# An attention and mixture-of-experts kernel: router exponential on Pool, probability copies one group ahead, another bank for two expert outputs, an earlier output product

**Profiler page.** One profiled execution on the slowest core, in us unless ns is written; L12 is line 12 of the kernel. 1 busy time (PEld: TensorE's weight loads), 2 busy tenths in 40 slices (PEclk: granted clock), 3 DMA queues, 4 the chain that ended last, 5 costly groups with the idle time before them and its releaser, 6 DMA issues.

```text
span 362.3 us, 7268 instructions
## 1 busy us (share of the span) xinstructions
PE 329.9 (91%) x2372; PEld 254.2 (70%) x2388; DVE 202.9 (56%) x606; ACT 197.8 (55%) x697; POOL 116.4 (32%) x171
## 2 busy tenths in 40 slices
PE   7999999999999879898898998989998798989886
PEld 6457866567797657587586786657777686767776
DVE  1621243625244774847649568586764876663553
ACT  1222123154553646457587596695857669867241
POOL 2060200012122134334644646567144534230100
PEclk9999999999999999999999999999999999999999
DMA  4995560620006011313141131230402223000000
GB/s 132 312 344 171 176 180 1 153 60 0 2 4 230 0 28 51 73 57 69 24 99 30 32 90 25 60 66 29 95 0 75 36 70 58 0 17 0 14 4 16
DMA packets 47657, 26.12 MB, mean 72 GB/s; under 512 B 22788, under 2 KB 44164, under 8 KB 47492
## 3 DMA queue, kind: packets, MB, share of 16 engines
q1 hardware_dynamic: 47188, 25.58, 26.0%
q10 hardware_dynamic: 432, 0.08, 0.1%
HBM read 21.97 MB, written 3.67 MB: 71 GB/s over the span
## 4 chain that ended last, share of the span: by engine, by line
PE 64%; DVE 16%; ACT 11%; issue 6%; DMA 1%; SPq 0%; DVEq 0%; ACTq 0%
PE bank L585 7%; PE bank L569 6%; PE bank L720 6%; PE bank L489 6%; PE bank L507 6%; PE bank L738 5%; PE bank L597 4%; PE bank L621 4%; PE bank L519 4%; PE bank L493 4%; PE bank L572 3%; DVE negmax L1076 3%; ACT prob L881 3%; DVE k L1092 2%; DVE sT L1155 2%
## 5 line engine op out<-in xcount | busy, mean ns | idle before, releaser
L1076 DVE TENSOR_REDUCE negmax<-bank 128x4 f32<-128x512 f32 x64 | 44.1, 688 | 37.8 <-PE bank L585 24.2
L412 POOL TENSOR_TENSOR prob<-prob,rinv 128x512 f32<-128x512 f32 x32 | 33.3, 1041 | 93.4 <-DVE rinv L1082 93.3
L881 ACT ACTIVATE prob<-bank,negmax 128x128 f32<-128x128 f32 x128 | 45.0, 364 | 25.5 <-DVE negmax L1076 25.5
L890 ACT ACTIVATE probT<-bank 128x512 f32<-128x512 f32 x64 | 37.9, 599 | 3.4 <-PE bank L597 3.3
L738 PE MATMUL bank<-hid_all,xTw 128*128 128x128 f32 x256 | 35.3, 282 | 2.0 <-ACT xTw L909 1.1
L585 PE MATMUL bank<-k,q 128*128 128x256 f32 x128 | 34.1, 388 | 2.9 <-ACT prob L881 2.8
L738 PEld LDWEIGHTS bank<-hid_all,xTw 128*128 128x128 f32 x256 | 31.7, 191 | 6.1 <-issue 3.7
L909 ACT ACTIVATE xTw<-bank 128x512 f32<-128x512 f32 x32 | 18.9, 597 | 27.5 <-PE bank L720 24.0
L720 PE MATMUL bank<-sT,hid_all 128*128 128x256 f32 x128 | 32.5, 388 | 0.3 <-ACT xTw L909 0.3
L990 DVE TENSOR_SCALAR hid_all<-bank 128x512 f32<-128x512 f32 x20 | 13.7, 691 | 32.1 <-PE bank L489 18.0
L1155 DVE SCALAR_TENSOR_TENSOR sT<-bank,wtok,sT 128x128 f32<-128x128 f32 x64 | 19.4, 344 | 15.8 <-PE bank L738 15.7
(11 more groups left out here) (151 smaller groups left out, 662.9 us busy)
## 6 DMA issues: line engine op xcount, KB each, us to landing
ew<-in_L_cond_expert_wi SPq DMA_DIRECT2D x8, 512.0 KB, 3.9
ew<-in_L_cond_expert_wo SPq DMA_DIRECT2D x8, 512.0 KB, 5.1
k_dram<-pieces SPq DMA_DIRECT2D x24, 96.0 KB, 1.7
ew<-q_dram SPq DMA_DIRECT2D x24, 96.0 KB
ew<-k_dram SPq DMA_DIRECT2D x24, 96.0 KB
hid_all<-in_L_ffn_w SPq DMA_DIRECT2D x1, 1024.0 KB, 5.0
sw<-in_L_cond_share_wi SPq DMA_DIRECT2D x3, 256.0 KB, 4.5
sw<-in_L_cond_share_wo SPq DMA_DIRECT2D x3, 256.0 KB, 5.4
```

What stands on the lines that cost most here:

```text
L412: g.tensor_tensor(part, part, rinv[t][b % 2][:, heads].unsqueeze(2).broadcast_to([P, HG, P]), ALU.mult).then_inc(norm_done[t], 1)
L881: last = a_(prob[t][b % 2][:, head, :], shown, ACT.Exp, bias=negmax[t][b % 2][:, head:head + 1], accum_out=rowsum[t][b % 2][:, head:head + 1])
L890: a_(probT[t][m % 2][:, :, :], b_probT[t][:, :], ACT.Copy).then_inc(pT_done[t], 1)
L1076: v.tensor_reduce(negmax[t][b % 2][:, g * HG:(g + 1) * HG], shown[:, :].rearrange("p (h k) -> p h k", h=HG), AX.X, ALU.max, negate=True).t ...
```

**Old kernel.**

- time, median of 3 runs: 366.31 us (363.94 to 366.42)
- time of the profiled execution: 364.36 us
- its span: 362.3 us
- TensorE (PE) busy: 329.9 us, 91%
- VectorE (DVE) busy: 202.9 us, 56%
- ScalarE (ACT) busy: 197.8 us, 55%
- GpSimd (POOL) busy: 116.4 us, 32%
- chain that ended last: PE 64%, DVE 16%, ACT 11%, issue 6%
- granted TensorE clock: 1.0 of full speed

**Task.**

```python
def _L0_ffn_ref(x, ln1_w, c_attn_w, c_proj_w, ln2_w, router_w, w1, w2):
    def attention(x, c_attn_w, c_proj_w):      # 16 heads of width 8, causal
        ...
        att = jax.nn.softmax(att, axis=-1)
        y = jnp.einsum('bhqk,bhkd->bhqd', att, v)
        y = y.transpose(0, 2, 1, 3).reshape(b, t, c)
        return y @ c_proj_w

    def moe_mlp(x, router_w, w1, w2):          # 8 experts, the best 2 of a token
        router_logits = xf @ router_w
        probs = jax.nn.softmax(router_logits.astype(jnp.float32), axis=-1)
        rw, sel = jax.lax.top_k(probs, K)
        rw = rw / rw.sum(axis=-1, keepdims=True)
        h = jax.nn.gelu(jnp.einsum('nc,ecf->enf', xf, w1e), approximate=False)
        y_all = jnp.einsum('enf,efc->nec', h, w2e)
        ...
    x = x + attention(layernorm(x, ln1_w), c_attn_w, c_proj_w)
    x = x + moe_mlp(layernorm(x, ln2_w), router_w, w1, w2)
    return x

x = x + _L0_attn_ref(_L0_cond_ref(x, itok_B_0_2, ...), ...)
x = x + _L0_ffn_ref(_L0_cond2_ref(x, itok_B_0_8, ...), ...)
```

**Modification.** The router's exponential leaves ScalarE and becomes a power with base e on Pool. In steps 9 to 12 ScalarE copies the transposed probabilities of group g+1 before the exponentials of group g. In steps where the first attention has no scores left, VectorE does the adapter's first norm after the row maximum of the second attention. `moe_out` of units 5 and 7 writes bank 6 (`b_out1`) instead of bank 0. The last entry's output product and second norm come before `moe_out` of unit 20, and two waits are changed to allow it. `euler` is a 128 x 1 tile of e, set at the start.

```diff
@@ -264,7 +266,7 @@
             return b_score[1 if m < both_from else m % 2]
 
         def moe_bank(k):
-            return b_proj if k < NE else (b_proj, b_adapt)[k % 2]
+            return b_proj if k < 4 or k % 2 == 0 else b_out1 if k < NE else b_adapt
 
         n_units = NE * (B // GM)
 
...
@@ -388,6 +390,7 @@
             g.tensor_copy(ident_bf[:, :], ident[:, :]).then_inc(const_done, 1)
             g.memset(ones[:, :], 1.0).then_inc(const_done, 1)
             g.memset(minus_half[:, :], -0.5).then_inc(const_done, 1)
+            g.memset(euler[:, :], math.e).then_inc(const_done, 1)
             link(g.memset(causal[:, :, :], 0.0))
             g.affine_select(out=causal[:, :, :], in_=causal[:, :, :], compare_op=ALU.is_ge, fill=NEG, base=0,
                             pattern=[[0, HG], [-1, P]], channel_multiplier=1).then_inc(const_done, 1)
...
@@ -428,8 +431,14 @@
                 g.tensor_copy(pieces[a % 2][:, 2 * NP:3 * NP - 1, :],
                               pieces[a % 2][:, NP:2 * NP - 1, :]).then_inc(split_done, 1)
 
+            def router_exp(grp):
+                part = slice(grp * GM, (grp + 1) * GM)
+                pool.wait_ge(r_shift, grp + 1)
+                g.tensor_tensor(r_c[:, part, :], euler[:, :].unsqueeze(2).broadcast_to([P, GM, NE]), r_a[:, part, :],
+                                ALU.pow).then_inc(r_exp, 1)
+
             for step in range(n_steps):
-                _, n1, _, a, n2, c2, _ = at_step(step)
+                _, n1, _, a, n2, c2, r = at_step(step)
                 if step == 1:
                     pool.wait_ge(ld_ffn, 80)
                     g.tensor_scalar(ca_s[:, 0:D], ca_s[:, 0:D], float(DH2) ** -0.5, None, ALU.mult).then_inc(ca_done, 1)
...
@@ -452,6 +461,8 @@
                     power(2, varz_done, c2 + 1, rstdz_done)
 
                     g.tensor_tensor(acc[:, c2, :], u2[:, :], x2[:, c2, :], ALU.add).then_inc(acc_init, 1)
+                if r is not None and r % GM == GM - 1:
+                    router_exp(r // GM)
 
 
         @block.tensor
...
@@ -534,7 +545,7 @@
 
             def gate_out(grp):
                 pe.wait_ge(gate_q, grp + 1)
-                pe.wait_ge(const_done, 4 + NE)
+                pe.wait_ge(const_done, 5 + NE)
                 mm(gate_bank[grp][:, GB:GB + GB * 4], ones[:, :], gq[:, :, :], start=True, stop=True).then_inc(gate_mm, 1)
 
             for k in range(group_jobs):
...
@@ -681,15 +692,17 @@
             def output2(b):
                 pe.wait_ge(oT2_done, b + 1)
                 if b:
-                    pe.wait_ge(zT_done, b)
+                    pe.wait_ge(zT_done, b if b < B - 1 else b - 1)
                 if b and b % GM == 0:
                     pe.wait_ge(lg_done, b // GM)
                 mm(b_out2[:, 128:256], oT2[:, :], cp_s[:, :], start=True, stop=True).then_inc(out2_psum, 1)
 
             def z_transpose(b):
                 pe.wait_ge(z_done, b + 1)
-                if b + 1 < B:
+                if b + 2 < B:
                     pe.wait_ge(oT2_done, b + 2)
+                elif b + 2 == B:
+                    pe.wait_ge(u2_done, B)
                 nc.tensor.transpose(b_out2[:, 256:384], z_s[:, :], ident[:, :]).then_inc(zT_psum, 1)
 
             def router(grp):
...
@@ -712,6 +725,8 @@
                     pe.wait_ge(pT_done[0], B * NG)
                 elif n == 5:
                     pe.wait_ge(x2_done, B)
+                elif n == NE + 1:
+                    pe.wait_ge(moe_acc, NE)
                 if e == 0:
                     pe.wait_ge(zT_done, GM * (g + 1))
                 if n >= 2:
...
@@ -725,8 +740,10 @@
                 e = k % NE
                 if k == 0:
                     pe.wait_ge(qv_evac, 4 * B)
-                elif k <= NE:
+                elif k <= 4:
                     pe.wait_ge(moe_acc, k)
+                elif k == 5:
+                    pe.wait_ge(gelu_done, NE)
                 elif k == NE + 1:
                     pe.wait_ge(qk_done, B)
                     pe.wait_ge(v_done, B)
...
@@ -793,6 +810,8 @@
                     project(pn, 4)
                 if a is not None:
                     y_transpose(a)
+                if c2 == B - 1:
+                    output2(c2)
                 moe(step, "w")
                 if c1 is not None:
                     output1(c1)
...
@@ -807,7 +826,7 @@
                 if r is not None and r % GM == GM - 1:
                     router(r // GM)
                 moe(step, "c")
-                if c2 is not None:
+                if c2 is not None and c2 < B - 1:
                     output2(c2)
                 moe(step, "d")
             moe_in(last_group)
...
@@ -907,11 +926,6 @@
                 if n >= 4:
                     act.wait_ge(moe_down, n - 3)
                 a_(hM[n % 4][:, :], hidden_moe(n)[:, :], ACT.Gelu).then_inc(gelu_done, 1)
-
-            def router_exp(grp):
-                part = slice(grp * GM, (grp + 1) * GM)
-                act.wait_ge(r_shift, grp + 1)
-                a_(r_c[:, part, :], r_a[:, part, :], ACT.Exp).then_inc(r_exp, 1)
 
             for j in range(6):
                 if j < 2:
...
@@ -934,7 +948,12 @@
                         exponentials(0, n1, g)
                     if pn is not None and g < 2:
                         evac_q(pn, g)
-                    if c2 is not None:
+                    if c2 is not None and n1 is None and c1 is None:
+                        if g == 0:
+                            evac_probs(1, c2, 0)
+                        if g + 1 < NG:
+                            evac_probs(1, c2, g + 1)
+                    elif c2 is not None:
                         evac_probs(1, c2, g)
                     if slot in up_in_slot:
                         relus(up_in_slot[slot])
...
@@ -945,8 +964,6 @@
                     if a is not None and g == 0:
                         act.wait_ge(f1_mm, 5 * a + 2)
                         a_(hA[:, :], b_adapt[0:A, 128:256], ACT.Relu, bias=ab1[a % 2][:, :]).then_inc(hA_done, 1)
-                    if g == 0 and step in weights_at:
-                        router_exp(weights_at[step])
                     if n2 is not None:
                         exponentials(1, n2, g)
                     for n in chunks_at.get((step, g), ()):
...
@@ -957,7 +974,6 @@
                 for place in "abcd":
                     for n in chunks_at.get((step, place), ()):
                         gelu(n)
-            router_exp(B // GM - 1)
             for n in range(last_group, n_units):
                 gelu(n)
 
...
@@ -1106,6 +1122,22 @@
 
             def standardise(k, dst, src):
                 link(v.tensor_scalar(dst, src, mv[:, k, 0:1], rstd[:, k:k + 1], ALU.subtract, ALU.mult))
+
+            def second_norm(c2):
+                dve.wait_ge(out2_psum, c2 + 1)
+                if c2:
+                    dve.wait_ge(acc_init, c2)
+                v.tensor_tensor(u2[:, :], b_out2[:, 128:256], u_all[:, c2, :], ALU.add).then_inc(u2_done, 1)
+                dve.wait_ge(u2_done, c2 + 1)
+                variance(2, u2[:, :], varz_done)
+
+            def first_norm(a):
+                dve.wait_ge(rstd_done, 2 * a + 1)
+                standardise(0, xn[:, :], x3[:, :])
+                link(v.tensor_tensor(xg[:, :], xn[:, :], agam[a % 2][:, :], ALU.mult))
+                v.tensor_tensor(u_all[:, a, :], xg[:, :], abet[a % 2][:, :], ALU.add).then_inc(u_done, 1)
+                dve.wait_ge(u_done, a + 1)
+                variance(1, u_all[:, a, :], var_done)
 
             def router_shift(grp):
                 part = slice(grp * GM, (grp + 1) * GM)
...
@@ -1184,13 +1216,8 @@
                         v.tensor_copy(x2T[:, :], b_adapt[:, 0:P]).then_inc(x2T_done, 1)
                     if pn is not None and g >= 2:
                         evac_k(pn, g - 2)
-                    if a is not None and g == 2:
-                        dve.wait_ge(rstd_done, 2 * a + 1)
-                        standardise(0, xn[:, :], x3[:, :])
-                        link(v.tensor_tensor(xg[:, :], xn[:, :], agam[a % 2][:, :], ALU.mult))
-                        v.tensor_tensor(u_all[:, a, :], xg[:, :], abet[a % 2][:, :], ALU.add).then_inc(u_done, 1)
-                        dve.wait_ge(u_done, a + 1)
-                        variance(1, u_all[:, a, :], var_done)
+                    if n1 is not None and a is not None and g == 2:
+                        first_norm(a)
                     if slot in up_in_slot:
                         relus(up_in_slot[slot])
                     if slot in down_in_slot:
...
@@ -1206,6 +1233,8 @@
                         combine(combine_in_slot[slot])
                     if c1 is not None and g == 2:
                         evac_o(c1, 0)
+                    if n1 is None and a is not None and g == 2:
+                        first_norm(a)
                     if a is not None and g == 1:
                         dve.wait_ge(f1_mm, 5 * a + 3)
                         dve.wait_ge(x2b_done, a + 1)
...
```

(13 more changed lines are left out.)

**Forecast.** TensorE was taken to bound the kernel from step 9 to the end, so only its stalls could be won. Terms: 1.1 + 0.4 + 0.6 + 1.0 - 0.8 = 2.3 us off 366.3, so 364.0 us, range 361.3 to 366.0.

**Outcome.** The edit cost 0.52% of the run time.

| | before | after |
|---|---|---|
| time, median of 22 runs each | 364.63 us | 366.27 us |
| lowest to highest | 363.09 to 367.10 us | 365.00 to 369.76 us |
| ratio after / before, 95% interval | | 1.0052, 1.0032 to 1.0072 |
| time of the profiled execution | 364.36 us | 366.11 us |
| its span | 362.3 us | 364.2 us |

The change made the kernel slower by half a per cent. A gain of 2.3 us was forecast, counted from 366.3 us, the median of three executions of the kernel before; over 22 that median is 364.63 us. TensorE has the same work; ScalarE lost 5.9 us of it. So the text looks at the waits and at the clock.

What follows compares the result with a forecast made beforehand.

Steps and rivals of the forecast that it cites:

- The end of the kernel: Tail: with no table load before the Gelu of unit 24, TensorE's wait for it goes, about 1.1 us off.
- Step 12: Step 12: two loads and a copy wait go, 0.4 us; the earlier output product of the last entry nets 0.6 us.
- Steps 10 and 11: Steps 10 and 11: load and exponentials start later, scores of group 2 wait for their bank; 0.4 us lost a step.
- Step 9: Step 9: waits for a probability copy, bank 0 and the adapter's y shrink, by 1.0 us together.
- The adverse case that was named: Steps 9 to 11: late exponentials stall TensorE 1.28 us each, the adapter's activation stalls step 9 further; ends at 367.5 us.
- the power on Pool: Rival from the experiments: the 2.9 us power on Pool holds the router or the normalisations; no chance given.
- VectorE's norm in its later place: Rival from the experiments: the later first norm, with Pool on the shared operands, delays y in step 9; no chance given.

**Why the prediction was wrong.**

The main cause of the half per cent: in steps 9 to 11 ScalarE copies the probabilities of group 1 before it does the exponentials of group 0. That copy has to wait for a transpose, and the table load and the exponentials wait behind it. With this taken out of steps 9 to 11 and all else of the change kept, the kernel took 361.6 us, 0.9922 of the time before. This order alone, put into the kernel before, gave 1.0159 of the time before (four executions, 367.6 to 373.1 us). In step 9 it shows in VectorE's wait for the exponentials of group 0, 1.1 us longer (VectorE's timeline, kernel before, then changed kernel; in brackets the idle time):

```profile
280.06 0.18 DVE L1082 RECIPROCAL rinv<-rowsum 128x4 f32<-128x4 f32 x1 [1.45 <-ACT sw L881]
```

```profile
279.54 0.18 DVE L1098 RECIPROCAL rinv<-rowsum 128x4 f32<-128x4 f32 x1 [2.55 <-ACT sw L900]
```

- **The end of the kernel, 1.1 us forecast.** Without the router's exponential on ScalarE no table load stands before the Gelu of unit 24, and TensorE's 1.1 us wait for it is gone. The stretch from the last transpose of z, the normalised input of the experts, to the end fell from 19.82 to 18.71 us. Right.
- **Step 12, 0.4 us for the copies and loads and 0.6 us for the earlier output product.** It fell from 17.00 to 16.07 us, 0.93 us: 0.45 up to the fourth transpose of probabilities and 0.48 behind it. Right in sum; the wait for a copy that went was 0.25 us, where 0.4 was assumed, and the new wait for the copy of the attention's output was 0.54 us, where 0.3 were allowed.
- **Steps 10 and 11, a charge of 0.4 us each.** The mechanism was right: the table load used to run while ScalarE had nothing else to do, and the scores of group 2 now wait for their bank. The size was off: +1.08 and +1.46 us, 2.5 us in place of 0.8. No row stood behind the 0.4. What is to be read is when the first exponential starts within the step: 4.37 us where it had been 2.59 in step 11, of which 1.18 are ScalarE's idle time before the copy and 0.60 the copy. The late exponentials then delay the end of the step too: the wait of TensorE for the attention output in step 11 is 1.67 us, where the kernel before had 0.53.
- **Step 9, where waits were to shrink by 1.0 us.** This step of the forecast failed, with the wrong sign: step 9 grew by 3.0 us. The sum took it that y, the adapter's normalised output, would come as before, so that faster copies and another bank could only shorten waits. But VectorE runs in order: it takes the reciprocal of group 0's sums, which needs the exponentials of group 0, before the adapter's sum and norm. From this reciprocal to y's transpose it is 7.79 us in both kernels (287.85 - 280.06 before, 287.33 - 279.54 after), in which VectorE is hardly ever idle, and the reciprocal came 1.1 us later into the step (5.73 us against 4.63). With the old order of copies and exponentials in step 9 alone y came exactly where it had come before, 12.42 us into the step; with VectorE's norm put back instead, it stayed at 13.52. The adapter's activation, which now also stands behind the copy, came 1.1 us later too, but TensorE had finished with its result at 277.2 us, 2.4 us before VectorE took it up. TensorE, which had its other work done sooner, waited 3.0 us for y in one piece.
- **The clock, which the forecast didn't have.** After this wait the granted clock was 0.5 for 6 us. With matrix products of no use put into four of TensorE's waits it stayed at 1.0 and step 9 took 19.98 us instead of 22.34, y arriving at the same time: 2.4 us of the loss are the clock, in that execution. All 22 executions of the changed kernel had a mean clock of 0.986 to 0.995. The faster kernel, with the copies ahead in step 12 alone, also lost 1.7 us to it in step 11, so it isn't bound to one place. The Trainium skill, "TensorE: Matmul & The Clock Gate", section "Part 1: The HAM clock gate", says of its cause: "the default state is throttled, and activity releases the throttle"; by that rule a wait of TensorE can be paid twice, and the trace agrees for the wait of 3.0 us, with 2.4 us on top. Which shorter waits bring the clock down stays open: the four of step 11 in the faster kernel stand in the kernel before too, where it stayed at 1.0.
- **The adverse case that was named** (exponentials held behind copies stall TensorE by a whole table load in three steps, 367.5 us). Its waits came: with the clock held at 1.0 by the products of no use, steps 9, 10 and 11 took 1.1, 1.3 and 1.5 us more than the same steps with the old order of copies. Its 367.5 us are not worked out; three loads of 1.28 us in place of the 0.8 us charged give 367.0. Its loss of 1.2 us (367.5 against 366.3) lies near the measured 1.6 by luck, since the 2.4 us of the clock are not in it.

Of the rivals, the power on Pool is not the cause of the loss: it takes 2.9 us (0.2 on ScalarE), and VectorE waits 0.7 us for it in step 10, but the kernel with the old copy order in steps 9 to 11 has it too and is faster than before. VectorE's norm in its later place doesn't cost either: 366.97 us with it put back, 366.27 without, intervals overlapping. What another bank for units 5 and 7 gave was not run alone: with the old copy order step 9 was 0.46 us shorter than before, while TensorE's wait for y grew from 0.7 to 2.0 us. That most of what the bank won went into that wait is likely, not shown.

Account from step 8 on, in the two profiled executions: +3.0, +1.1 and +1.5 us in steps 9 to 11, -0.3, -0.9 and -1.1 in steps 8, 12 and the tail, 3.2 us in all. Three parts make it up: 3.9 us of waits from the copy order in steps 9 to 11 and 2.4 us of the clock, less 3.1 us that the rest of the change gives (in the kernel with the old order there: 0.3, 0.5, 0.2, 0.9 and 1.2 us in steps 8, 9, 10, 12 and the tail). The terms of gain in the forecast were 3.1 us too. That the sums agree is luck: step 9 gave half of its 1.0 us, and steps 8 and 10, for which nothing was forecast, gave the other half.

The medians differ by 1.6 us, not by 3.2. Why isn't shown in full, but two things are. The profiled execution of the kernel before had a clock of 1.0, and half of its executions don't: of 42 others, 21 had a mean of 0.991 to 0.995 and took 364.1 to 366.9 us, and 21 had 0.998 to 1.0 and took 363.0 to 364.6. So the kernel before loses time to the clock too, in places that no trace shows. And the two profiled executions differ by 1.3 us the other way in the first products of the kernel, which no line of the change touches: sixteen records took 8.38 us before and 7.21 after.

**What to carry to other kernels.**

On an engine that runs in order, an instruction moved ahead is free only if its input is there: look up when the input is ready in the trace, and add its idle time, plus everything that is queued behind it, to each consumer's start. A table load costs nothing where the engine would have idled; put a wait before it and its 1.28 us are on the path. And a stall of TensorE should be charged with the chance of a slower clock after it: where the clock fell in the steps followed here it cost 1.6 to 2.4 us, after one wait of 3.0 us and, in some executions and not in others, after several shorter ones.

**What the runs showed of the hardware.**

- A wait of 3.0 us of TensorE in step 9 (the engine idle) was followed by 6 us at half clock, and the same eight records of products, 1.16 us before, took 1.91 us. A wait of 2.0 us in the same place left the clock at 1.0.
- Waits alike don't always give a clock alike. Waits of 0.4, 0.4, 0.5 and 0.4 us in step 11 were followed by a clock of 0.53 and 0.61 in the kernel with the copies ahead in step 12 alone (17.60 us for the step), and by 1.0 in the kernel before (15.93 us). Waits of 1.2, 1.7 and 0.4 us in step 11 were followed by 1.0 in the changed kernel (17.39 us) and by 0.61 and 0.53 in the one with the old order in step 9 (18.98 us).
- Pool's power took 0.55 us for 128 x 1 elements and 2.92 us for 128 x 16, 0.16 us for each further element of a row.
- VectorE's product of two SBUF tiles of 128 x 128 took 0.29 us, and 1.01 us while Pool multiplied by the inverse sums; it ended 0.15 us after Pool (283.73 against 283.58; timelines of VectorE and Pool, changed kernel, step 9):

```profile
282.72 1.01 DVE L1137 TENSOR_TENSOR eT<-eT,agam 128x128 f32<-128x128 f32 x1
283.76 0.29 DVE L1138 TENSOR_TENSOR sT<-eT,abet 128x128 f32<-128x128 f32 x1
```

```profile
282.53 1.05 POOL L415 TENSOR_TENSOR sw<-sw,rinv 128x512 f32<-128x512 f32 x1 [1.18 <-DVE rinv L1098]
```

The Trainium skill, "GPSIMD Engine Reference", section "8. Key points", says that Pool shares its SBUF interfaces with VectorE, with contention for instructions with two SBUF inputs; the trace agrees, with 0.7 us for one such instruction. In the kernel before, VectorE's normalisation, with one tile as input and two values for each row, took 1.21 us beside the same work of Pool (286.26 us), and 0.34 to 0.36 us in two other places of the step.
